# The norm limit and three layer normalisations rewritten as VectorE reductions over pairs and threes

### What does this kernel compute?

```python
def step(M, chunk):                       # lax.scan over the 8 chunks
    eta, alpha, gate = ...                # one number per batch
    outputs = einsum('bci,boi->bco', chunk, M)
    err = v_target - einsum('boi,bi->bo', M, k_mean)
    M_new = alpha * M + eta * err[:, :, None] * k_mean[:, None, :]
    M_new = gate * M_new + (1.0 - gate) * M
    M_norm = sqrt(sum(M_new * M_new))
    scale = minimum(MAX_NORM / (M_norm + 1e-06), 1.0)
    return M_new * scale, outputs

x = layernorm(x + attn(x))                # normalisation 0
rn = layernorm(x) * gamma + beta          # normalisation 1, for the router
comb = top2(softmax(rn @ gate_w.T))
y = sum over experts of comb * (gelu(x @ w1.T) @ w2.T)
out = layernorm(x + y)                    # normalisation 2
```

### What was edited?

Every small VectorE step of the norm limit and of the three normalisations that was a `tensor_tensor`, a `tensor_scalar` or a `scalar_tensor_tensor` becomes a `tensor_reduce` over a last axis of two or three numbers, which lie beside each other in one tile. The constants (-0.5, 1/D, LN_EPS, 1.0) are written into these tiles once, at the start. The norm limit goes from seven steps to five: its root is added to a guard term, inverted, and the minimum of that and the decayed scale is taken; one multiply that forms the guard term is new on GpSimd. The squares on ScalarE carry a scale factor, which replaces multiplications by 30 and by 1/D. The reductions of normalisations 0 and 2 take one dependent step more than the steps they replace, as do those of normalisation 1.

```diff
             def norm_root(g):
+                pool.wait_ge(si_set, g + 1)
+                pool.tensor_tensor(norm_guard[:, :, 1], group(lrate_inverse, g)[:, :, 1], c_guard[:], ALU.mult)
                 wait_event(pool, norm_step, NORM_IN, NORM_STEPS, g)
-                pool.tensor_tensor(nrm[1][:], nrm[0][:], c_root[:], ALU.pow).then_inc(norm_step[NORM_ROOT // 2], 1)
+                pool.tensor_tensor(norm_guard[:, :, 0], norm2[:], c_root[:], ALU.pow).then_inc(norm_step[NORM_ROOT // 2], 1)
...
             def row_sums(i, g):
-                wait_event(dve, [ln_step[i]], 0, 2, g)
-                dve.tensor_tensor(ln[i][0][:], st[i][:, :, 1], st[i][:, :, 4], ALU.add)
-                dve.tensor_tensor(ln[i][1][:], st[i][:, :, 1], st[i][:, :, 4], ALU.subtract)
-                dve.tensor_tensor(ln[i][2][:], st[i][:, :, 2], st[i][:, :, 5], ALU.add).then_inc(ln_step[i], 1)
-
-            def row_squares(i, g):
-                wait_event(dve, [ln_step[i]], 1, 2, g)
-                dve.scalar_tensor_tensor(out=ln[i][3][:], in0=ln[i][1][:], scalar=0.25, in1=ln[i][1][:],
-                                         op0=ALU.mult, op1=ALU.mult)
-                dve.tensor_scalar(ln[i][4][:], ln[i][2][:], 1.0 / D, LN_EPS, ALU.mult, ALU.add).then_inc(ln_sq[i], 1)
+                dve.wait_ge(ln_step[i], 4 * g + 1)
+                dve.tensor_reduce(st_scaled[i][:].rearrange("p q (h f) -> p (q h) f", h=2)[:, :, 1:3],
+                                  st[i][:].rearrange("p q (h f) s -> p (q h) f s", h=2)[:, :, 1:3, :], AX_X, ALU.mult).then_inc(ln_step[i], 1)
+
+            def row_terms(i, g):
+                halves_of = st_scaled[i][:].rearrange("p q (h f) -> p q f h", h=2)
+                dve.wait_ge(ln_step[i], 4 * g + 2)
+                dve.tensor_reduce(gap[i][:], halves_of[:, :, 1, :], AX_X, ALU.subtract)
+                dve.tensor_reduce(rows[i][:, :, 0:3:2], halves_of[:, :, 1:3, :], AX_X, ALU.add).then_inc(ln_step[i], 1)
+
+            def row_gaps(i, g):
+                dve.wait_ge(ln_step[i], 4 * g + 3)
+                dve.tensor_reduce(terms[i][:, :, 1], gap[i][:].unsqueeze(2).to_broadcast([P, TILES, 2]), AX_X, ALU.mult).then_inc(ln_step[i], 1)
...
             def x1_squares(g):
-                dve.wait_ge(x1sq_set, g + 1)
-                dve.scalar_tensor_tensor(out=ln[1][3][:], in0=x1sum[:], scalar=-1.0 / (D * D), in1=x1sum[:],
-                                         op0=ALU.mult, op1=ALU.mult)
-                dve.tensor_scalar(ln[1][4][:], x1sq[:], 1.0 / D, LN_EPS, ALU.mult, ALU.add).then_inc(ln_sq[1], 1)
+                wait_event(dve, [ln_step[1]], 0, 2, g)
+                dve.tensor_reduce(terms[1][:, :, 1], sum_terms[:, :, 0:3:2], AX_X, ALU.mult).then_inc(ln_step[1], 1)
...
             def shift(i, g):
                 dve.wait_ge(ln_rstd[i], g + 1)
-                dve.scalar_tensor_tensor(out=ln[i][7][:], in0=ln[i][0][:], scalar=-0.5, in1=ln[i][6][:],
-                                         op0=ALU.mult, op1=ALU.mult).then_inc(ln_bias[i], 1)
+                dve.tensor_reduce(bias[i][:], shift_pair[i], AX_X, ALU.mult).then_inc(ln_bias[i], 1)
...
-                if step == NORM_MULT:
-                    op = dve.tensor_tensor(nrm[2][:], nrm[1][:], scale_d[:], ALU.mult)
-                elif step == NORM_ADD:
-                    op = dve.tensor_scalar(nrm[3][:], nrm[2][:], 1e-6, None, ALU.add)
+                if step == NORM_SUM:
+                    op = dve.tensor_reduce(norm_sum[:], norm_guard[:], AX_X, ALU.add)
                 elif step == NORM_INV:
-                    op = dve.reciprocal(nrm[4][:], nrm[3][:])
-                elif step == NORM_MIN:
-                    op = dve.tensor_scalar(nrm[5][:], nrm[4][:], MAX_NORM, 1.0, ALU.mult, ALU.min)
+                    op = dve.reciprocal(limits[:, :, 0], norm_sum[:])
                 elif step == SCALE:
-                    op = dve.tensor_tensor(scale[:], nrm[5][:], scale_d[:], ALU.mult)
+                    op = dve.tensor_reduce(group(decay_scale, g + 1)[:, :, 1], limits[:], AX_X, ALU.min)
...
-                dve.tensor_tensor(scale_d[:], group(decay, g), scale[:], ALU.mult).then_inc(sd_set, 1)
+                dve.tensor_reduce(limits[:, :, 1], group(decay_scale, g), AX_X, ALU.mult).then_inc(sd_set, 1)
```

More of the change, by code:

```diff
@@ L63 @@
 MAX_LR, MIN_DECAY, MAX_NORM, NORM_EPS, LN_EPS = 0.2, 0.5, 30.0, 1e-5, 1e-5
-NORM_IN, NORM_ROOT, NORM_MULT, NORM_ADD, NORM_INV, NORM_MIN, SCALE = range(7)
-NORM_STEPS = 7
+NORM_IN, NORM_ROOT, NORM_SUM, NORM_INV, SCALE = range(5)
+NORM_STEPS = 5
 L_SCALED, L_LOGIT, L_MAX, L_DOWN, L_INV, L_HALF, L_EXP, L_ESUM, L_EINV = range(9)
@@ L150, in build @@
         krow = sb("krow", [ROWS, G, P], F32R)
-        rate_th = sb("rate_th", [P, TOK])
+        r2 = sb("r2", [P, TILES, D])
+        rate_th = r2[:].rearrange("p q c -> p (q c)")
         rate_sum = sb("rate_sum", [P, B])
@@ L158, in build @@
         gate_rep = sb("gate_rep", [P, P])
-        decay = sb("decay", [P, G * B])
-        lrate = sb("lrate", [P, G * B])
+        decay_scale = sb("decay_scale", [P, G * B, 2])
+        lrate_inverse = sb("lrate_inverse", [P, G * B, 2])
+        decay, lrate = decay_scale[:, :, 0], lrate_inverse[:, :, 0]
         c_half = sb("c_half", [P, ALL_TILES])
         c_root = sb("c_root", [P, B])
+        c_guard = sb("c_guard", [P, B])
         c_one = sb("c_one", [ROWS, P])
@@ L169, in build @@
         mss = sb("mss", [P, B])
-        scale = sb("scale", [P, B])
-        scale_d = sb("scale_d", [P, B])
-        scale_i = sb("scale_i", [P, B])
         err_scale = sb("err_scale", [P, B])
-        nrm = [sb(f"nrm{i}", [P, B]) for i in range(6)]
+        norm2, norm_sum = sb("norm2", [P, B]), sb("norm_sum", [P, B])
+        norm_guard = sb("norm_guard", [P, B, 2])
+        limits = sb("limits", [P, B, 2])
         ot = sb("ot", [P, B, AUG])
@@ L186, in build @@
         rt = sb("rt", [P, TOK])
-        st = [sb(f"st{i}", [P, TILES, 6]) for i in range(3)]
-        ln = [[sb(f"ln{i}_{j}", [P, TILES]) for j in range(9)] for i in range(3)]
+        st = {i: sb(f"st{i}", [P, TILES, 6, 2]) for i in (0, 2)}
+        st_scaled = {i: sb(f"st_scaled{i}", [P, TILES, 6]) for i in (0, 2)}
+        gap = {i: sb(f"gap{i}", [P, TILES]) for i in (0, 2)}
+        rows = {i: sb(f"rows{i}", [P, TILES, 5]) for i in (0, 2)}
+        bias = {i: sb(f"bias{i}", [P, TILES]) for i in (0, 2)}
+        terms1 = sb("terms1", [P, TILES, 3])
+        shift_pair = {i: rows[i][:, :, 0:2] for i in (0, 2)}
+        terms = {0: rows[0][:, :, 2:5], 1: terms1[:], 2: rows[2][:, :, 2:5]}
+        var_eps = [sb(f"var_eps{i}", [P, TILES]) for i in range(3)]
+        rstd1 = sb("rstd1", [P, TILES])
+        rstd = {0: shift_pair[0][:, :, 1], 1: rstd1[:], 2: shift_pair[2][:, :, 1]}
         x1 = [sb(f"x1_{i}", [P, TILES, D]) for i in range(2)]
@@ L207, in build @@
         x1_junk = sb("x1_junk", [P, TILES, D])
-        x1sum, x1sq = sb("x1sum", [P, TILES]), sb("x1sq", [P, TILES])
+        sum_terms = sb("sum_terms", [P, TILES, 3])
+        x1sum, x1sq = sum_terms[:, :, 0], terms[1][:, :, 0]
         comb = sb("comb", [P, E, TILES])
@@ L218, in build @@
         acc = [sb(f"acc{i}", [P, TOK]) for i in range(2)]
-        r2 = sb("r2", [P, TILES, D])
         def result(g):
@@ L244, in build @@
         sd_set, si_set, es_set = sem("sd_set"), sem("si_set"), sem("es_set")
-        ln_step, ln_sq, ln_var, ln_rstd, ln_bias = (sems(n, 3) for n in ("ln_step", "ln_sq", "ln_var", "ln_rstd", "ln_bias"))
+        ln_step, ln_var, ln_rstd, ln_bias = (sems(n, 3) for n in ("ln_step", "ln_var", "ln_rstd", "ln_bias"))
         x1_set, x1sq_set, x1t_mm, x1t_hi_set, x1t_lo_set, logit_mm = (sem(n) for n in (
@@ L308, in group @@
         def group(t, g):
-            return t[:, bass.ds(g * B, B)] if not isinstance(g, int) else t[:, g * B:(g + 1) * B]
+            return t[:, bass.ds(g * B, B), :] if not isinstance(g, int) else t[:, g * B:(g + 1) * B, :]
         def xgroup(g):
@@ L376, in _ @@
             pool.memset(c_one[:], 1.0).then_inc(const_set, 1)
-            pool.memset(scale[:], 1.0).then_inc(const_set, 1)
-            pool.wait_ge(const_set, 6)
+            pool.memset(decay_scale[:, 0:B, 1], 1.0).then_inc(const_set, 1)
+            pool.memset(c_guard[:], 1e-6 / MAX_NORM).then_inc(const_set, 1)
+            for i in (0, 2):
+                for h in range(2):
+                    pool.memset(st[i][:, :, 3 * h + 1, 1], -0.5)
+                    pool.memset(st[i][:, :, 3 * h + 2, 1], 1.0 / D)
+            pool.memset(sum_terms[:, :, 1], -1.0 / (D * D))
+            for i in range(3):
+                pool.memset(terms[i][:, :, 2], LN_EPS).then_inc(const_set, 1)
+            pool.wait_ge(const_set, 10)
             def token_norms(i):
@@ L393, in power @@
                 pool.wait_ge(ln_var[i], g + 1)
-                pool.tensor_tensor(ln[i][6][:], ln[i][5][:], c_half[:, 0:TILES], ALU.pow).then_inc(ln_rstd[i], 1)
```

(109 more changed lines are left out.)

### What does the profiler show before the change?

The page is one execution under the profiler, slowest core; times in us unless marked ns, Lnnn a source line. Parts: engine busy times, 40 slices in busy tenths (PEclk is TensorE's granted clock), DMA queues, the critical chain, the costliest instruction groups (busy, mean ns, idle before and its releaser), DMA issues.

```text
span 326.9 us, 4800 instructions
## 1 busy us (share of the span) xinstructions
PE 272.9 (83%) x1281; PEld 201.5 (62%) x1281; DVE 282.7 (86%) x709; ACT 213.0 (65%) x608; POOL 226.7 (69%) x186
## 2 busy tenths in 40 slices
PE   0877968899989698996989888996988979999950
PEld 0344836676757566683757656774757758678730
DVE  1899699899899978998699978999789987998893
ACT  2368668847686746954677736955587758688542
POOL 1541584997978766787587874878587887878861
PEclk9988599999999979998999979999899999989997
DMA  7940006000700061001700042000700033006000
GB/s 227 417 179 3 0 0 261 1 0 5 258 0 0 35 217 42 1 2 38 253 0 0 32 146 112 0 0 35 257 0 3 32 107 153 1 32 239 23 33 32
DMA packets 8756, 25.96 MB, mean 79 GB/s; under 512 B 1184, under 2 KB 2208, under 8 KB 8736
## 3 DMA queue, kind: packets, MB, share of 16 engines
q1 hardware_dynamic: 8304, 25.53, 21.7%
q10 hardware_dynamic: 432, 0.20, 0.2%
HBM read 23.49 MB, written 2.23 MB: 79 GB/s over the span
## 4 chain that ended last, share of the span: by engine, by line
DVE 34%; PE 29%; POOL 18%; issue 13%; ACT 4%; DMA 2%; POOLq 0%; SPq 0%; DVEq 0%; ACTq 0%
POOL acc L402 8%; PE hp L1437 4%; POOL h_lo L407 4%; DVE ln L850 4%; DVE h_lo L801 4%; PE hp L1439 4%; PE hp L1438 4%; PE ca L1343 3%; DVE ym L816 3%; POOL ln L394 3%; PE yp L1464 3%; POOL nrm L425 3%; PE yp L1457 2%; PE yp L1458 2%; DVE kept L902 2%
## 5 line engine op out<-in xcount | busy, mean ns | idle before, releaser
L560 ACT ACTIVATE h_hi<-hp 128x512 fp32r<-128x512 f32 x128 | 76.7, 599 | 50.1 <-PE hp L1439 26.5
L402 POOL TENSOR_TENSOR acc<-acc,ym 128x512 f32<-128x512 f32 x54 | 76.7, 1420 | 13.0 <-DVE ym L816 11.6
L566 ACT ACTIVATE h_full<-hp 128x512 f32<-128x512 f32 x128 | 77.3, 604 | 0.0
L407 POOL TENSOR_TENSOR h_lo<-h_full,h_hi 128x512 fp32r<-128x512 f32 x48 | 66.7, 1395 | 6.6 <-ACT h_full L566 6.0
L801 DVE TENSOR_TENSOR h_lo<-h_full,h_hi 128x512 fp32r<-128x512 f32 x80 | 67.1, 847 | 0.0
L1437 PE MATMUL hp<-x1t_hi,w_hi 128*128 128x512 f32 x128 | 58.9, 460 | 1.4 <-POOL w_lo L389 0.9
L394 POOL TENSOR_TENSOR ln<-ln,c_half 128x4 f32<-128x4 f32 x24 | 24.4, 1018 | 45.3 <-DVE ln L838 45.2
L1457 PE MATMUL yp<-h_hi,w_hi 128*128 128x512 f32 x128 | 54.9, 429 | 0.2 <-issue 0.2
L1439 PE MATMUL hp<-x1t_lo,w_hi 128*128 128x512 f32 x128 | 52.3, 409 | 0.0
L1438 PE MATMUL hp<-x1t_hi,w_lo 128*128 128x512 f32 x128 | 52.1, 407 | 0.0
L1458 PE MATMUL yp<-h_hi,w_lo 128*128 128x512 f32 x128 | 51.8, 404 | 0.0
(11 more groups left out here) (172 smaller groups left out, 520.0 us busy)
## 6 DMA issues: line engine op xcount, KB each, us to landing
combb<-comb_dram SPq DMA_DIRECT2D x32, 512.0 KB, 5.3
xt<-in_x_chan SPq DMA_DIRECT2D x4, 520.0 KB, 8.3
xtok<-in_x_tok SPq DMA_DIRECT2D x4, 512.0 KB, 7.6
out_dev<-xtok SPq DMA_DIRECT2D x7, 256.0 KB, 2.0
combb<-in_w1t SPq DMA_DIRECT2D x2, 512.0 KB, 11.2
combb<-in_w2t SPq DMA_DIRECT2D x2, 512.0 KB, 12.7
out_dev<-xtok SPq DMA_DIRECT2D x2, 128.0 KB, 1.7
cst<-in_consts SPq DMA_DIRECT2D x1, 169.0 KB, 5.2
```

What stands on the lines that cost most here:

```text
L402: pool.tensor_tensor(acc[parity][:], acc[parity][:], ym[:, (e - 1) % YM_RING, :], ALU.add).then_inc(y_added[(e - 1) // 2], 1)
L407: pool.tensor_tensor(h_lo[:, n % H_RING, :], h_full[:, n % FULL_RING, :], h_hi[:, n % H_RING, :].bitcast(F32), ALU.subtract).then_inc(h_lo ...
L560: act.activation(h_hi[:, n % H_RING, :], hp[n % H_BANKS][:], ACT.Gelu)
L566: act.activation(h_full[:, n % FULL_RING, :], hp[n % H_BANKS][:], ACT.Gelu).then_inc(h_full_set[n // FB], 1)
```

### How long did it take before?

| what | value |
|---|---|
| time, median of 3 runs | 330.79 us (327.09 to 330.83) |
| profiled execution: own time, span | 328.93 us, 326.9 us |
| VectorE busy | 282.7 us (86%), 709 instructions |
| TensorE busy | 272.9 us (83%) |
| GpSimd busy | 226.7 us (69%), 186 instructions |
| ScalarE busy | 213.0 us (65%) |
| chain that ended last, by engine | VectorE 34%, TensorE 29%, GpSimd 18%, issue 13% |
| GpSimd copy of the key rows (L421), 24x128, mean | 448 ns |
| norm limit, reciprocal (L922), 128x8, mean | 203 ns |
| layer norms, first sum (L826), 128x4, mean | 186 ns |

### What was predicted before the run?

VectorE was taken to bound a loop body's second half. Per body 4.2 us, less 1.5 inherited, 0.2 multiply and 0.1 extra steps, left 2.4: 12 us in five bodies plus 3 outside, 15 us; forecast 316 us, between 307 and 326.

### Did it help?

The kernel now needs 5.4% less time.

The kernel after takes 311.56 us (median of 4 runs, 310.48 to 312.98) against 330.81 us: a ratio of 0.946, with a 95% interval from 0.936 to 0.955.

The account below looks back on a forecast made before the run.

Parts of the forecast that it names:

- The small steps are stalls that reductions don't have: VectorE's norm limit: steps of 1.03 to 1.25 us on 8 numbers wait for GpSimd's reads; a reduction takes 0.19 us.
- Four steps are worth 4.2 us in a body, two of them because the first and the last become reductions: Norm limit: first and last step take about 0.15 us as reductions, two middle ones are gone; 4.2 us a body.
- 1.5 us of it will be inherited by the comparisons, the low parts and the mask: Unchanged VectorE comparisons, low parts and top-2 mask will now meet GpSimd's additions, taking back 1.5 us of the 4.2 us.
- Nothing is won ahead of the root, and GpSimd's multiply costs 0.2 us: Ahead of the norm's root: GpSimd's new multiply, under its 0.45 us key copy, costs about 0.2 us.
- The long shift: VectorE's shift from 201.18 to 203.08: gives little, since the error product behind it has two SBUF operands and inherits the wait.
- 2.4 us in each of five bodies and 3 us outside, 15 us in all: Whole kernel: some 2.4 us in each full body, 12 us, plus about 3 us in first body and tail.

### Why was the prediction right in its total and wrong in some of its terms?

The main cause of the gain of 5.4% is that VectorE's small steps of the norm limit no longer wait for GpSimd instructions, above all two of them: the addition of 1e-6 and the minimum, 1.04 and 0.93 us in the mean on 8 numbers. Turning only these two into reductions, with seven steps kept (the 1e-6 left out, the factor of 30 moved to the squares), took the kernel with the new normalisations from a ratio of 0.972 to the kernel before down to 0.937; a part of that is the clock's, which fell in three of five full bodies of the first and in none of the second. The kernel after stands at 0.946. With GpSimd's additions cut to 8 of 512 columns, in one run, the two untouched steps took 0.24 and 0.16 us, so it is GpSimd that holds them up. The second part of the gain is TensorE's clock: in four of the five full bodies of the kernel before the granted clock fell to 0.50 for some microseconds at the turn, in the kernel after in none. In the fifth, at a clock of 1.00 in both kernels, 1.86 us were won (35.63 to 33.77 us); in the other four it was 2.8 to 4.2 us. Taking 1.86 us for each body as what the instructions gave is an estimate; it leaves some 9 of the 16.1 us to them and some 7 to the clock.

- *The small steps are stalls that reductions don't have.* Right: the rewritten steps take 0.14 to 0.19 us. The Trainium skill, page "SBUF — State Buffer", section "Who interferes with whom", says that VectorE's `tensor_scalar` can contend with GpSimd for a shared port pair, that its instructions with two SBUF inputs contend with a GpSimd instruction that reads SBUF, and that `tensor_reduce` on this chip never does. The traces agree: 1.20 us for the scalar step of the kernel before against 0.17 us for the reduction in its place, in the kernel with the two reductions.
- *Four steps are worth 4.2 us in a body, two of them because the first and the last become reductions.* This step was wrong. With just the new sum and minimum, the first and last of the steps, put back to two operands, the kernel took 312.72 us against 311.56 us, no measurable difference, though the sum cost 1.24 us again and the top-2 mask 1.22 us: one comparison and the low parts behind waited less in turn (0.41 instead of 1.49 us, and two low parts 1.27 instead of 2.83 us).
- *1.5 us of it will be inherited by the comparisons, the low parts and the mask.* The mechanism was right for the comparisons and the low parts, the size too small. From the limit's first step to the scaled outputs a body of 37.31 us won 2.46 us (10.28 to 7.82 us), 1.7 us less than 4.2. Behind the outputs three low parts took 4.57 us instead of 1.91; at a clock of 1.00 in both kernels the stretch from there to the memory residual grew by 1.4 us (5.25 to 6.66 us). The mask did not inherit: it took 0.18 instead of 1.02 us, and the product behind it 1.27 instead of 0.22 us.
- *Nothing is won ahead of the root, and GpSimd's multiply costs 0.2 us.* The multiply took 0.20 us. But 0.77 us were won there (15.43 to 14.66 us from the experts' residual to the limit), to which the squares for the router's normalisation contribute: they no longer wait (0.71 us before, 0.14 and 0.17 us for the two steps after). The long shift of 1.90 us did give little, as said: the error product behind it went from 0.17 to 1.71 us.
- *2.4 us in each of five bodies and 3 us outside, 15 us in all.* Measured 3.0 us in the mean of the five bodies and 1.1 us outside, 16.1 us of span. The total came near by luck: the instructions gave less than the sum had it (1.86 us in the body where the clock was the same), and a term that it lacked, the clock, made up for that. In the kernel before the stretch from the outputs to the memory residual took 6.75 us with the drop and 5.25 us in the body without it. The kernel after has no drop there and lost the 1.5 us again to the low parts: its stretch took 6.2 to 7.27 us.

What stays open is what lets the clock fall. In the kernel before TensorE had sat idle 2.61 us ahead of the drop, in the kernel after 0.48 us. With eight spare matmuls in that place of the kernel before, the clock stayed at 1.00 at all five turns, which fits the idle time as the cause there; but it fell in another place of two of the five bodies, behind idle times that the others have too, and the kernel took 333.9 us. How much each of the waits ahead of the outputs is worth without the clock was not measured by itself.

### What carries over to other kernels?

Look for VectorE instructions on a handful of numbers that take about as long as a GpSimd instruction beside them; where they end with it, write them as reductions over a last axis of two or three. Then ask which instruction behind takes over the wait: here the first and the last step of the limit gained nothing, since their waits moved to a comparison and to low parts with two operands a little later, and the two steps between them paid. When the path shortens, check the granted clock body by body before crediting the instructions.

### What did the runs show of the hardware that was not expected?

A held-up VectorE instruction doesn't always get in after the GpSimd instruction that runs when it starts: the error product of 191.63 us lasted 1.71 us, to the end of the second of two low parts on GpSimd that follow each other from 190.80 to 193.32 us. The wait seems to fall on GpSimd at times: its product of the scaled outputs took 2.54 us in the kernel before, where VectorE's two low parts beside it were not held up (1.27 us), and 1.74 us in the kernel after, where they were (2.83 us). And the drop of TensorE's clock to 0.50 went with 1.5 us more in a body of the kernel before (6.75 against 5.25 us from the outputs to the memory residual), more than the longest step of the norm limit took (1.25 us).
